# Parts of q and k by way of a scratch in DRAM, and stack loads for two units at once

**Trace summary.** How to read it: one execution, slowest core, us unless ns; L and a number is a source line. 1 busy time by engine, 2 the same in 40 slices (tenths; PEclk the granted TensorE clock), 3 DMA queues, 4 the chain that set the end, 5 groups by cost and what they waited for, 6 DMA issues and landing times.

```text
span 229.0 us, 5609 instructions
## 1 busy us (share of the span) xinstructions
PE 206.6 (90%) x1920; PEld 164.4 (72%) x1920; DVE 162.1 (71%) x364; ACT 140.9 (61%) x278; POOL 125.3 (55%) x237
## 2 busy tenths in 40 slices
PE   7879789989779999999899999789989889899993
PEld 7647687867667677669697878478877667677672
DVE  6665577998956698787748788667768669962552
ACT  2461532545768866676965785658777787867520
POOL 7219971567738674754655563719743645556401
PEclk9999999999999999999999999999999999999999
DMA  6999015545520455554035546420454555301102
GB/s 212 283 406 318 18 21 104 106 86 102 107 38 4 89 99 93 102 94 88 3 54 92 103 84 136 92 53 0 86 131 85 106 123 98 86 3 48 50 0 92
DMA packets 15817, 22.30 MB, mean 97 GB/s; under 512 B 5166, under 2 KB 5422, under 8 KB 15790
## 3 DMA queue, kind: packets, MB, share of 16 engines
q1 hardware_dynamic: 14686, 21.62, 41.9%
q10 hardware_dynamic: 1104, 0.34, 0.6%
HBM read 7.00 MB, written 2.10 MB: 40 GB/s over the span
## 4 chain that ended last, share of the span: by engine, by line
SPq 54%; PE 12%; POOL 10%; DMA 10%; ACT 6%; issue 5%; DVE 2%; DVEq 0%; ACTq 0%
SPq L345 51%; POOL parts L419 5%; DMA stack<-parts 5%; DMA stack<-in_w_all 3%; PE o_bank L885 3%; POOL w_lo L405 2%; POOL qk_rot L410 2%; ACT parts L478 2%; ACT parts L486 2%; PE misc_bank L761 2%; PE misc_bank L763 2%; PE misc_bank L762 2%; PE t_bank L861 2%; DMA o_t<-in_bias 1%; ACT row_bank L515 1%
## 5 line engine op out<-in xcount | busy, mean ns | idle before, releaser
L671 DVE TENSOR_REDUCE mx<-row_bank 128x4 f32<-128x512 f32 x96 | 63.8, 686 | 15.7 <-PE row_bank L834 15.3
L439 POOL TENSOR_SCALAR_AFFINE_SELECT probs<-probs 128x256 f32<-128x256 f32 (+1 forms) x96 | 45.4, 484 | 41.3 <-ACT probs L526 39.4
L526 ACT ACTIVATE probs<-t_bank 128x512 f32<-128x512 f32 x96 | 52.9, 596 | 13.7 <-PE t_bank L861 13.4
L515 ACT ACTIVATE row_bank<-row_seed 128x512 f32<-128x512 bf16 x64 | 38.0, 602 | 20.8 <-DVE mx L671 20.5
L804 PE MATMUL misc_bank<-w_lo,x_hi 128*128 128x512 f32 (+2 forms) x128 | 44.0, 355 | 0.0
L805 PE MATMUL misc_bank<-w_hi,x_lo 128*128 128x512 f32 (+2 forms) x128 | 42.6, 344 | 0.0
L834 PE MATMUL row_bank<-stack 96*128 96x128 bf16 x384 | 33.8, 220 | 7.5 <-DMA stack<-parts 5.5
L834 PEld LDWEIGHTS row_bank<-stack 96*128 96x128 bf16 x384 | 24.1, 97 | 15.7 <-DMA stack<-parts 9.0
L802 PE MATMUL misc_bank<-w_hi,x_hi 128*128 128x512 f32 (+2 forms) x128 | 31.3, 362 | 3.3 <-ACT w_hi L462 1.7
L861 PE MATMUL t_bank<-stack 99*128 99x256 bf16 (+1 forms) x256 | 31.5, 247 | 0.7 <-ACT probs L526 0.6
L410 POOL TENSOR_TENSOR qk_rot<-qk_rot,rope_sin_part 128x512 f32<-128x512 f32 x16 | 20.4, 1282 | 12.3 <-DVE rope_sin_part L628 12.2
(11 more groups left out here) (109 smaller groups left out, 326.3 us busy)
## 6 DMA issues: line engine op xcount, KB each, us to landing
stack<-parts SPq DMA_DIRECT2D x192, 64.0 KB, 2.4
stack<-in_w_all SPq DMA_DIRECT2D x4, 512.0 KB, 5.9
out<-fin SPq DMA_DIRECT2D x7, 256.0 KB, 2.4
xs<-in_x SPq DMA_DIRECT2D x3, 512.0 KB, 10.4
stack<-in_w_all SPq DMA_DIRECT2D x2, 580.0 KB, 8.4
probs<-in_w_out SPq DMA_DIRECT2D x2, 512.0 KB, 10.9
xs<-in_x SPq DMA_DIRECT2D x2, 256.0 KB, 2.7
v_bias<-in_bias SPq DMA_DIRECT2D x1, 256.0 KB, 4.0
```

Of the source, the lines that this page charges most:

```text
L439: pool.affine_select(out=own, in_=own, compare_op=ALU.is_ge, fill=0.0, base=0, pattern=[[0, heads], [1, P]], channel_multiplier=-1).then_i ...
L515: nc.scalar.activation(row_bank[n % 2][:, :], row_seed[:, :], ACT.Copy).then_inc(row_seeded, 1)
L526: nc.scalar.activation(probs[:, n % NPR, :], t_bank[n % 2][:, :], ACT.Exp, scale=SCALE).then_inc(exp_done, 1)
L671: dve.tensor_reduce(m[:, o:o + 4, (2, 0, 1)[i]], row_bank[n_ % 2][:, :].rearrange("p (h n) -> p h n", h=4), AX.X, ALU.max).then_inc(row_ma ...
```

**Old kernel.**

| quantity | before |
|---|---|
| median of three runs | 232.28 us (231.72 to 232.81) |
| profiled execution | 230.82 us |
| span of the profile | 229.0 us |
| TensorE busy | 206.6 us (90%) |
| VectorE / ScalarE / GpSimd busy | 162.1 / 140.9 / 125.3 us |
| TensorE busy from 40 to 200 us | 148.3 us, the sum of eight windows of 20 us |
| granted TensorE clock, mean | 0.998 |
| chain that ended last, largest share | SyncE's issue of the stack DMA (line 345), 51% |
| DMA engines, mean share of the main queue | 41.9% |

**Reference program.**

```python
xn = layernorm(x)                        # x: 4 batches x 256 tokens x 512
q, k, v = split(xn @ qkv_w + qkv_b)      # 32 heads of 16
q, k = rope(q), rope(k)
scores = q @ k.T / 4 + causal * -66504.0
s = softmax(scores) @ v @ out_w + out_b
gates = softmax over the top 2 of 4 of (xn @ router_w.T)
delta = sum over e of gates[e] * 4 * (xn @ A[e].T) @ B[e].T
out = x + s * silu(delta)
```

**Modification.** From batch 1 on, two DMA of 768 KB (`spill`) copy the parts of q and of k to DRAM, and six DMA of 128 KB then fill two units of `stack` from there. Four such pair loads serve a batch. The columns of q and k are reordered on the host, so that a partition of `parts` is (dimension, unit) rather than (unit, dimension); the rotation reads its cosines and sines by that order, and batch 0 takes its partitions with a stride of eight. The first `qkt` of batches 2 and 3 waits for the spill instead of the stack loads. The cosine table and the bias rows move from SyncE's queue to ScalarE's, the value bias goes behind the other weights, and one wait is added in GpSimd's second normalisation step. `TURNS` is replaced whole; a few of its lines are shown.

```diff
--- before.py
+++ after.py
...
 TURNS = """
...
-stack.0.2 stack.0.3 stack.0.4 ln_apply*2 seed proj.0.0.2.12 proj.0.1.3.23 proj.0.0.2.3 xt ln_stats xt
...
+ln_stats bias ln_stats ln_apply weights ln_apply xt proj.0.0.0.0 weights*4 xt proj.0.0.0.123 proj.0.0.1.0123
...
+proj.2.0.1.012 spill tt*2 proj.2.0.1.3 row rmax msplit ln_apply gmt tt spill qkt tt pv ln_stats tt*2 ov qkt mid
+proj.2.1.1.012 mt proj.2.1.1.3 proj.2.1.0.0 seed proj.2.1.0.1 stack.1.0 row*2 rmax*2 seed tt proj.2.1.0.2 seed
...
@@ -84,6 +83,7 @@
         kinds[kind] = [(n,) for n in range(3 * NB * NU)]
     for kind in ("qkt", "mid"):
         kinds[kind] = [(b, t, w) for b in range(NB) for t in range(2) for w in range(2)]
+    kinds["spill"] = [(b, w) for b in range(1, NB) for w in range(2)]
     kinds["seed"] = [(n,) for n in range(3 * NB * NU) if n % 3 != 1]
     for kind in ("msplit", "mt", "pv", "ov"):
         kinds[kind] = [(s,) for s in range(NB * NU // 2)]
@@ -207,6 +207,8 @@
         gm_t = sb("gm_t", [2 * ER, S], F32R)
 
 
+        spill = [nc.dram_tensor(f"spill{b}", (6, P, 4 * S), BF16, kind="Internal").ap() for b in range(1, NB)]
+
         w_raw = stack[:, :, :, :].rearrange("p a h s -> p (a h s)").bitcast(F32)
         wo_raw = probs[:, :, :].rearrange("p a n -> p (a n)")[:, 0:KC * E].rearrange("p (k n) -> p k n", k=KC)
         expert_raw = ctx_n[:, 0, :]
@@ -249,6 +251,7 @@
         rope_done = sem("rope_done")
         qh_ready, mid_ready, parts_ready = sem("qh_ready"), sem("mid_ready"), sem("parts_ready")
         stack_in = [sem(f"stack_in{u}") for u in range(NU)]
+        pair_in, spilled = [sem(f"pair_in{g}") for g in range(NG)], sem("spilled")
         row_seed_ready, row_opened = sem("row_seed_ready"), sem("row_opened")
         row_seeded, row_full, row_max = sem("row_seeded"), sem("row_full"), sem("row_max")
         mp_ready, max_joined = sem("mp_ready"), sem("max_joined")
@@ -312,14 +315,8 @@
                 if i == NWQ:
                     sp.dma_start(xs[:, 1, :, :], x_v[1]).then_inc(x_in[NT], 16)
                 sp.dma_start(raw, source[:, k:k + 2, :]).then_inc(w_in[i], 16)
-                if i == 1:
-                    sp.wait_ge(bias_split, 1)
-                    sp.wait_ge(bias_zeroed, 1)
-                    for row, part in enumerate((bias_hi, bias_lo)):
-                        sp.dma_start(bias_rows[row:row + 97:32, 0:E].rearrange("c (p j) -> c p j", j=BC).bitcast(F32),
-                                     part).then_inc(bias_rows_in, 16)
+                if i == NWQ - 1:
                     sp.dma_start(v_bias[:, :], bias[0:1, 2 * E:3 * E].broadcast_to([P, E])).then_inc(v_bias_in, 16)
-                    sp.dma_start(rope_t[:, :, :, :], rope.rearrange("(t p) a d -> p t a d", p=P)).then_inc(rope_in, 16)
             for part in range(2):
                 sp.dma_start(expert_raw[part * ER:(part + 1) * ER, :], experts_b).then_inc(eb_in, 16)
             for b in range(2, NB):
@@ -337,13 +334,28 @@
                 if kind == "stack":
 
                     _, b, u = step
-                    sp.wait_ge(parts_ready, 4 * (b + 1))
-                    if b:
-
-                        sp.wait_ge(t_full, 3 * (NU * (b - 1) + u + 1))
-                    for slot, (qp, kp) in enumerate(((0, 0), (0, 1), (0, 2), (1, 0), (1, 1), (2, 0))):
-                        sp.dma_start(stack[D * slot:D * (slot + 1), :, 4 * u:4 * u + 4, :],
-                                     parts[D * u:D * (u + 1), qp:4 + kp:3 + kp - qp, :, :]).then_inc(stack_in[u], 16)
+                    pairs = ((0, 0), (0, 1), (0, 2), (1, 0), (1, 1), (2, 0))
+                    if b == 0:
+                        sp.wait_ge(parts_ready, 4)
+                        for slot, (qp, kp) in enumerate(pairs):
+                            sp.dma_start(stack[D * slot:D * (slot + 1), :, 4 * u:4 * u + 4, :],
+                                         parts[u::NU, qp:4 + kp:3 + kp - qp, :, :]).then_inc(stack_in[u], 16)
+                    else:
+
+                        sp.wait_ge(spilled, 32 * b)
+                        sp.wait_ge(t_full, 3 * (NU * (b - 1) + u + 2))
+                        kept = spill[b - 1].rearrange("a (d u) n -> d a (u n)", d=D)
+                        for slot, (qp, kp) in enumerate(pairs):
+                            sp.dma_start(stack[D * slot:D * (slot + 1), :, 4 * u:4 * u + 8, :]
+                                         .rearrange("d a h s -> d a (h s)"),
+                                         kept[:, qp:4 + kp:3 + kp - qp, 4 * S * u:4 * S * (u + 2)]
+                                         ).then_inc(pair_in[u // 2], 16)
+                if kind == "spill":
+
+                    _, b, w = step
+                    sp.wait_ge(parts_ready, 4 * b + 3 + w)
+                    sp.dma_start(spill[b - 1].rearrange("a p n -> p a n")[:, 3 * w:3 * w + 3, :],
+                                 parts[:, 3 * w:3 * w + 3, :, :].rearrange("p a g s -> p a (g s)")).then_inc(spilled, 16)
                 if kind == "wo" and step[3] == KC - 1:
                     _, b, t, k = step
                     f = NT * b + t
@@ -396,6 +408,9 @@
                     _, b, t = step
                     pool.wait_ge(stats_ready, nth[step] + 1)
                     link(pool.tensor_scalar(ln_ve[:, t, :], ln_mv[:, t, 1:2], EPS, None, ALU.add))
+                    if b == 0 and t == 1:
+
+                        pool.wait_ge(xn_ready, 1)
                     pool.tensor_tensor(ln_rs[:, t, :], ln_ve[:, t, :], neg_half[:, t, :],
                                        ALU.pow).then_inc(rstd_ready, 1)
                 if kind == "weights" and step[2] >= 4:
@@ -451,6 +466,12 @@
         @block.scalar
         def _(act):
             act.dma_start(bias_raw, bias.rearrange("o (p j) -> (o p) j", p=P)).then_inc(bias_in, 16)
+            act.dma_start(rope_t[:, :, :, :], rope.rearrange("(t p) a d -> p t a d", p=P)).then_inc(rope_in, 16)
+            act.wait_ge(bias_split, 1)
+            act.wait_ge(bias_zeroed, 1)
+            for row, part in enumerate((bias_hi, bias_lo)):
+                act.dma_start(bias_rows[row:row + 97:32, 0:E].rearrange("c (p j) -> c p j", j=BC).bitcast(F32),
+                              part).then_inc(bias_rows_in, 16)
             for step in ORDER:
                 kind = step[0]
                 if kind == "experts":
@@ -473,8 +494,10 @@
                     wait_misc_full(act, step)
                     if b and nth[step] % 4 == 0:
 
-                        for u in range(NU):
-                            act.wait_ge(stack_in[u], 96 * b)
+                        for u in range(NU if b == 1 else 0):
+                            act.wait_ge(stack_in[u], 96)
+                        if b > 1:
+                            act.wait_ge(spilled, 32 * (b - 1))
                     nc.scalar.activation(parts[:, 3 * w, :, t * P:(t + 1) * P],
                                          misc(step)[:, :].rearrange("p (g n) -> p g n", g=4),
                                          ACT.Copy).then_inc(qh_ready, 1)
@@ -622,14 +645,14 @@
                         dve.wait_ge(rope_in, 16)
                     if r >= 2:
                         dve.wait_ge(rope_done, r - 1)
-                    q = misc(step)[:, :].rearrange("p (h d) -> p h d", d=D)
-                    dve.tensor_tensor(qk_rot[:, t, w, :].rearrange("p (h d) -> p h d", d=D), q,
-                                      cos_t[:, t:t + 1, :].broadcast_to([P, H, D]), ALU.mult)
+                    cos = cos_t[:, t, :].unsqueeze(1).unsqueeze(3).broadcast_to([P, 4, D, NU])
+                    sin = sin_t[:, t, :].rearrange("p (a d) -> p a d", a=2).unsqueeze(1).unsqueeze(4)
+                    dve.tensor_tensor(qk_rot[:, t, w, :].rearrange("p (g d u) -> p g d u", g=4, u=NU),
+                                      misc(step)[:, :].rearrange("p (g d u) -> p g d u", g=4, u=NU), cos, ALU.mult)
                     dve.tensor_tensor(
-                        rope_sin_part[:, r % 2, :].rearrange("p (h a d) -> p h a d", a=2, d=HALF),
-                        misc(step)[:, :].rearrange("p (h a d) -> p h a d", a=2, d=HALF)[:, :, ::-1, :],
-                        sin_t[:, t, :].rearrange("p (a d) -> p a d", a=2).unsqueeze(1).broadcast_to([P, H, 2, HALF]),
-                        ALU.mult).then_inc(misc_freed(step), 1)
+                        rope_sin_part[:, r % 2, :].rearrange("p (g a d u) -> p g a d u", g=4, a=2, u=NU),
+                        misc(step)[:, :].rearrange("p (g a d u) -> p g a d u", g=4, a=2, u=NU)[:, :, ::-1, :, :],
+                        sin.broadcast_to([P, 4, 2, HALF, NU]), ALU.mult).then_inc(misc_freed(step), 1)
                 if kind == "proj" and step[3] >= 2 and step[4] == KC - 1:
                     _, b, t, c, k = step
                     wait_misc_full(dve, step)
@@ -823,7 +846,7 @@
                     n = step[1]
                     U, i = n // 3, n % 3
                     b, u = U // NU, U % NU
-                    pe.wait_ge(stack_in[u], 96 * (b + 1))
```

(45 more changed lines are left out.)

**Predicted.** SyncE's issue of stack loads was taken to set the batches' pace, with TensorE close behind as the next bound. The sum was 232.3 - 10 regained + 4 lost = 226.3 us; predicted 226 us, between 219 and 234 us.

**Effect.** The edit cost 2.2% of the run time.

| quantity | before | after |
|---|---|---|
| median | 232.0 us (230.62 to 232.81) | 237.42 us (234.39 to 238.15) |
| ratio to before, 95% interval | | 1.0219 [1.0134, 1.0303] |
| profiled execution | 230.82 us | 237.09 us |
| span of the profile | 229.0 us | 235.4 us |
| TensorE busy / idle in the span | 206.6 / 22.4 us | 211.0 / 24.4 us |

The kernel became about 2% slower. A median here is over all runs of a kernel, while ratios and intervals take its fast runs alone, and the traces of the two kernels with fewer loads in flight and of the old kernel without the wait, further down, were taken on slow runs. Idle time is the span less the busy time. Both kernels issue the same 1920 matmuls, so of the 6.4 us between the spans 2.0 us are idle time and 4.4 us are the same matmuls taking longer.

The account below looks back on a forecast made before the run.

Parts of the forecast that it names:

- SyncE's issue of the stack loads as the pace of the batches: Ring of stack loads and parts' rewriting: issue has 51% of the chain; loads would take 17.7 instead of 32.5 us a batch.
- 10 us at best to be regained by TensorE: TensorE's waits for the stack, 5.5 us, and the parts' remainder, 3.5 us, would go, plus 1 us in the start.
- the parts' remainder: TensorE's wait for the rest of the parts before the next transposition, 3.5 us, counted as regainable.
- 4 us for the latency through DRAM and for new waits: Loss between a batch's parts and first scores: some 11 us through DRAM, mostly hidden, and new waits in the new order.
- The strongest way to the other side: Scores too soon behind the spill show the latency: 3 times 5 us lost against 10 regained, about 237 us; slower: 0.18.
- 1 us from the constants: In the start, bias and tables leave the weights' queue, regaining 1 us of the 1.7 us wait for weights.

**Why the prediction was wrong.**

The main cause: the row maxima, a transfer of 12 KB that the transposed scores need at once, was held up beside spills and pair loads. In the kernel before it landed 2.1 to 2.7 us after its issue each time; in the changed kernel seven of sixteen took 3.7 to 6.3 us. TensorE waited 7.9 us for them, which it had not done before, and behind the longest of these stalls its clock fell. With that wait alone taken away (the transposed scores take a constant, the transfer and all other traffic stay) the changed kernel took 225.25 us, 0.9746 [0.9692, 0.9800] of the kernel before, where the whole change had 1.0219 [1.0134, 1.0303]. The same edit in the kernel before moved nothing that can be measured (0.9979 [0.9941, 1.0017]).

- **SyncE's issue of the stack loads as the pace of the batches: right.** The share of all SyncE's issues in the chain fell from 54% to 14%, and TensorE's wait for the stack from 5.5 us to 2.4 us (0.5 for direct loads, 1.9 for pair loads).
- **10 us at best to be regained by TensorE (5.5 for the stack, 3.5 for the parts' remainder, 1 for the start): near.** The stack's wait fell by 3.1 us, that for the parts' remainder from 3.5 to 0.4 us, and that for the weights, 1.7 us, is gone: 7.9 us. That the kernel without the wait for the row maxima came to 225.25 us, beside a forecast of 226 us, fits but does not prove the sum, for it still waits 2.3 us for the bias rows.
- **4 us for the latency through DRAM and for new waits: the step that failed.** It looked only at the data that takes the new way, the parts, and there it was even cautious: a spill of 768 KB landed in a median of 4.3 us and not in the estimated 8.9, and the first scores behind it waited 1.9 us in all. It left out what else uses the DMA engines at that time. The new waits for other data were 7.9 us for the row maxima and 2.3 us for the bias rows, 10.2 us, while all other idle time fell by 8.2 us (from 22.4 to 14.2 us).
- **The granted clock was not in the sum.** Idle time rose by only 2.0 us, but the 1920 matmuls took 211.0 us instead of 206.6; 10.2 - 8.2 + 4.4 = 6.4 us is the whole difference of the spans. After three stalls of 1.9 to 3.0 us, for the bias rows, the row maxima and a pair load, the granted clock of the next stretch was 0.50 to 0.88, which is in part time at 1.2 instead of 2.4 GHz, an estimated 1.7 us each. With the wait for the maxima gone the matmuls took 206.1 us, but not all of that is its doing: the stall for the bias rows was still there, and the clock happened not to fall behind it. At the same mean clock, 0.992, the changed kernel took 234.39 us and the one without the wait 224.68 to 226.27 us. The clock goes with how far apart the changed kernel's runs lie: 234.39 us at 0.992, 237.75 us at 0.971. What the fall of the clock costs without the stall was not tried.
- **The strongest way to the other side, 237 us, by the spill's latency in each batch: the right time by another way, which is luck.** It counted 5 us in each of three batches; measured were 1.9 us in all. That latency is real: with spill and pair loads in the old order it cost three waits of 18.6 us in all, and 250.45 us. The new order hides it.
- **1 us from the constants: wrong sign.** On ScalarE's queue the bias rows were issued behind six loads of weights instead of two and landed 9.9 us after their issue instead of 3.6; TensorE waited 2.3 us, and the first stack load began at 34.5 us instead of 31.9. Yet with the constants put back the kernel still took 235.69 us (1.0193 [1.0131, 1.0255]), which can't be told from the whole change. So this is no main cause; what it would be worth once the maxima no longer stall was not tried.

How the transfer is held up is shown as far as this: with six, three and two pair loads in flight, the wait for it was 7.9, 4.9 and 1.6 us. Of the five waits in the changed kernel only two, 4.6 us, stand beside pair loads; the maxima issued at 75.85, 109.48 and 154.81 us went out beside a spill, 3.3 us. The waits beside pair loads went to 1.7 us with three in flight and to none with two; the spills were not paced, and with two in flight the whole wait that is left, 1.6 us, stands beside one. Each of the five waits is shorter than what its transfer took beyond 2.7 us, so by this trace none would have been with the old time to landing, and the new order does not ask for the maxima too early. The Trainium skill, "DMA: Bandwidth & Descriptors", section "Issuing engines are not separate DMA queues", says that transfers issued by different engines end up on the same 16 DMA engines and interleave there, so that a second queue saves only issue time. This case agrees for the large transfers: on ScalarE's queue, seven transfers of the row maxima took 3.7 to 6.3 us and the bias rows 9.9 us, with SyncE's spills, pair loads or weight loads in flight. Among direct stack loads of 64 KB on SyncE's queue the row maxima took 2.1 to 2.7 us in the kernel before. Why the one kind holds them up and the other not, and which part of a DMA engine they wait for, stays open.

**What to carry to other kernels.**

When a change makes bulk transfers larger and lets them be issued faster, list the small transfers that run at the same time and that somebody waits for; they can pay for it, though they are on another queue. Read how long each takes from issue to landing, before and after, and look at the row of DMA shares beside the chain: in the kernel before no slice behind the start passed 6 tenths and the 12 KB transfers landed within 2.7 us; here slices reach 7 to 9 tenths, and in or next to these the seven late ones lie. And a stall of TensorE of 2 to 3 us can be followed by a stretch at half clock, so price it above its own length.

**What was not expected of the hardware.**

- An issue on SyncE took a median of 0.42 us when the load came from DRAM (72 issues), and 0.59 us from one on-chip tile to another (48 issues): a saving in time per issue that the forecast did not count.
- The stall of 2.3 us for the bias rows was followed by a granted clock of 0.86, 0.50 and 0.78 in one profile; in that of the kernel without the wait for the maxima, the same stall of 2.3 us was followed by a granted clock of 1.00. The same gap cost an estimated 1.7 us on top of its own length in one run and nothing more in the other. A stall of 1.7 us for the row maxima was followed by 0.64 and 0.51 in the kernel with its constants put back, and by 1.00 in the changed kernel.
